# Split fp32r similarities for pairs 2 to 7, and a later load of the fifth expert's gate/up weights

**Profile.** How to read it: one execution, slowest core, us unless ns; L and a number is a source line. 1 busy time by engine, 2 the same in 40 slices (tenths; PEclk the granted TensorE clock), 3 DMA queues, 4 the chain that set the end, 5 groups by cost and what they waited for, 6 DMA issues and landing times.

```text
span 561.9 us, 11872 instructions
## 1 busy us (share of the span) xinstructions
PE 546.0 (97%) x3884; PEld 456.4 (81%) x3884; DVE 415.4 (74%) x866; ACT 234.1 (42%) x415; POOL 322.1 (57%) x320
## 2 busy tenths in 40 slices
PE   8998999999999999999999899999999999999994
PEld 6776788778779779779778678888888888888884
DVE  4888977878877877977966787747866666666664
ACT  3435342555453463363353766133333333333331
POOL 0535493496395396296294383716786556666544
PEclk9999999999999999999999999999999999999998
DMA  7901206306508607605365623666677665666661
GB/s 254 311 15 39 76 2 74 116 24 139 214 2 170 206 2 164 211 1 170 119 270 184 225 88 113 232 218 181 198 170 197 195 186 188 188 195 198 196 180 37
DMA packets 46505, 83.55 MB, mean 149 GB/s; under 512 B 11584, under 2 KB 30528, under 8 KB 46432
## 3 DMA queue, kind: packets, MB, share of 16 engines
q1 hardware_dynamic: 38736, 64.27, 37.3%
q0 software_dynamic: 6048, 15.39, 10.4%
q10 hardware_dynamic: 1664, 3.15, 1.6%
HBM read 60.85 MB, written 22.34 MB: 148 GB/s over the span
## 4 chain that ended last, share of the span: by engine, by line
PE 91%; DVE 3%; POOL 2%; issue 1%; DMA 1%; ACT 1%; POOLq 0%; ACTq 0%; DVEq 0%
PE duo L1660 51%; PE duo L2057 9%; PE duo L1902 6%; PE duo L1716 5%; PE duo L1738 4%; PE duo L2067 3%; PE duo L1906 2%; PE duo L1892 1%; PE duo L1838 1%; PE duo L1946 1%; DMA raw_qk<-L_attn_w_k 1%; PE duo L1796 1%; PE duo L1882 1%; PE duo L1814 1%; PE duo L1676 1%
## 5 line engine op out<-in xcount | busy, mean ns | idle before, releaser
L1660 PE MATMUL duo<-w_gu_hi,xsT 128*128 x320 | 107.7, 399 | 0.0
L1660 PE MATMUL duo<-x1T,wsgu 128*128 128x512 f32 x384 | 93.2, 395 | 0.0
L1660 PEld LDWEIGHTS duo<-x1T,wsgu 128*128 128x128 f32 x384 | 71.0, 188 | 15.6
L935 POOL TENSOR_TENSOR turned<-turned,swapped 128x1024 f32<-128x1024 f32 x16 | 38.5, 2419 | 65.4 <-DVE swapped L1140 65.4
L1076 POOL DMA_INDIRECT out_rows<-of,seat x39 | 39.3, 1009 | 56.4 <-DVE of L1617 54.2
L1660 PEld LDWEIGHTS duo<-w_gu_hi,xsT 128*128 128x128 f32 x320 | 59.7, 188 | 11.5
L1660 PE MATMUL duo<-w_gu,xsT 128*128 x160 | 61.5, 384 | 0.0
L1572 DVE SCALAR_TENSOR_TENSOR eh<-duo,seat,e_act 128x512 f32<-128x512 f32 x38 | 28.5, 751 | 41.0 <-PE duo L1660 37.3
L1149 DVE TENSOR_TENSOR sims<-duo,causal 128x512 f32<-128x512 f32 x64 | 41.2, 685 | 15.2 <-ACT sims L682 15.1
L1067 POOL DMA_INDIRECT xz<-xz_d,seat x39 | 44.9, 1151 | 9.2 <-issue 9.0
L682 ACT ACTIVATE sims<-duo 128x256 f32<-128x256 f32 x64 | 21.1, 381 | 68.7 <-PE duo L1716 68.3
(11 more groups left out here) (194 smaller groups left out, 1280.9 us busy)
## 6 DMA issues: line engine op xcount, KB each, us to landing
dn_rest<-dn_lo_d SPq DMA_DIRECT2D x39, 512.0 KB
w_gu<-L_ffn_gate_up_proj SPq DMA_DIRECT2D x8, 1024.0 KB, 7.5
x_in<-x_t SPq DMA_DIRECT2D x8, 512.0 KB
x_res<-L_attn_x SPq DMA_DIRECT2D x8, 512.0 KB, 4.3
xz_d<-zs SPq DMA_DIRECT2D x8, 512.0 KB
dn_raw<-L_ffn_down_proj SPq DMA_DIRECT2D x8, 512.0 KB
dn_hi_d<-dn_top SPq DMA_DIRECT2D x8, 512.0 KB, 3.4
dn_lo_d<-dn_low SPq DMA_DIRECT2D x8, 512.0 KB
```

Of the source, the lines that this page charges most:

```text
L935: nc.gpsimd.tensor_tensor(turned[:, g, :, :], turned[:, g, :, :], swapped[:, g, :, :], ALU.add)\
L1660: last = mm(out_, left(a, k), right(b, k), start=start and k == 0 and n == 0, stop=stop and k == kt - 1 and n == len(PASSES) - 1)
```

**Timings so far.**

| what | us |
|---|---|
| median of 3 runs | 563.41 (563.34 to 563.79) |
| profiled execution, its own time | 563.67 |
| profiled execution, span | 561.9 |
| TensorE matmul busy | 546.0 (97%) |
| TensorE weight load busy | 456.4 (81%) |
| VectorE busy | 415.4 (74%) |
| GpSimd busy | 322.1 (57%) |
| ScalarE busy | 234.1 (42%) |

**Task.**

```python
q, k, v, g = (x @ w + b for each of the four)      # then eight heads of 32
q = q * cos + multiply_by_i(q) * sin               # k likewise
sim = einsum('bhnd,bhsd->bhns', q, k / sqrt(32)) * decay_mask
ret = einsum('bhns,bhsd->bhnd', sim, v)            # then a norm per head
x = layernorm(x + (silu(g) * ret) @ w_o + b_o)
logits = x @ router_w.T                            # top 1, sigmoid of it
routed = down[e] of (up * silu(gate)) of (x * score)
shared = (silu(x @ shared_gate_w) * (x @ shared_up_w)) @ shared_down_w
x = layernorm(x + shared + routed)
```

**Modification.** For pairs 2 to 7, ScalarE copies each half of `turned` (four heads, queries and keys) to a rounded fp32r tensor `qk_hi`, VectorE subtracts it to get the rest `qk_lo`, and a quad's similarities are three passes of fp32r products that accumulate. Pairs 0 and 1 stay as they were. The memory of `turned`, `cross` and `swapped` is given out a second time, in the same order and sizes, as `qk_lo`, `qk_room` (unused) and `qk_hi`. The load of the fifth expert's gate/up weights moves from step 7, behind the last `turned`, to step 8, behind the last similarities.

```diff
-            turned = p_sb("turned", [P, 2, 2, TOK])
-            cross = p_sb("cross", [P, 2, 2, TOK])
-            swapped = p_sb("swapped", [P, 2, 2, TOK])
+            with ExitStack() as whole:
+                turned = tensors(whole)("turned", [P, 2, 2, TOK])
+                cross = tensors(whole)("cross", [P, 2, 2, TOK])
+                swapped = tensors(whole)("swapped", [P, 2, 2, TOK])
+            qk_lo = p_sb("qk_lo", [P, 2, 2, TOK], F32R)
+            qk_room = p_sb("qk_room", [P, 2, 2, TOK])
+            qk_hi = p_sb("qk_hi", [P, 2, 2, TOK], F32R)
...
+        def split_qk(a):
+            return 2 <= a < PAIRS
...
                     sp.wait_ge(sig.turned_ok, 2 * PAIRS)
                     gate_up_in(3)
-                    gate_up_in(4)
                     gate_up_in(5)
...
                     gate_up_in(7)
                     sp.wait_ge(sig.s_ps, 8 * PAIRS)
                     gate_up_in(2)
+                    gate_up_in(4)
...
+            def qk_high(t, g):
+
+                if split_qk(t):
+                    act.wait_ge(sig.turned_ok, 2 * t + g + 1)
+                    nc.scalar.activation(qk_hi[:, g, :, :], turned[:, g, :, :], ACT.Copy)\
+                        .then_inc(sig.qk_top, 1)
...
-                    gate_act(t, [0] if t == 1 else range(KT))
+                    gate_act(t, [0])
+                    qk_high(t, 0)
+                    if t != 1:
+                        gate_act(t, [1])
...
                     shared_act(f, 0)
+                    qk_high(t, 1)
                     h_high(f, 0)
...
+            def qk_low(t, g):
+
+                if split_qk(t):
+                    dve.wait_ge(sig.qk_top, 2 * (t - 2) + g + 1)
+                    nc.vector.tensor_tensor(qk_lo[:, g, :, :], turned[:, g, :, :], f32(qk_hi[:, g, :, :]),
+                                            ALU.subtract).then_inc(sig.qk_rest, 1)
...
                     variance(a)
+                qk_low(t, 0)
                 if has(t + 1):
                     x_lo(t + 1)
...
                         h_low(f, 0)
+                        qk_low(t, 1)
                         shared_product(f, 1)
                         group_norm(a)
                         h_low(f, 1)
...
+            qk_parts = (qk_hi, qk_lo)
+
             def similarities(a, quad):
 
                 b, g = quad % 2, quad // 2
-                pe.wait_ge(sig.turned_ok, 2 * a + g + 1)
+                if split_qk(a):
+                    pe.wait_ge(sig.qk_rest, 2 * (a - 2) + g + 1)
+                else:
+                    pe.wait_ge(sig.turned_ok, 2 * a + g + 1)
...
                         rows = slice(HD * i, HD * (i + 1))
-                        last = mm(sim_duo(a, j)[:, i % 2, SEQ * kb:SEQ * kb + SEQ - P * kb],
-                                  turned[rows, g, 1, key:key + P], turned[rows, g, 0, key:SEQ * (b + 1)],
-                                  start=True, stop=True)
-                        if kb and i % 2:
-                            last.then_inc(sig.s_ps, 1)
+                        to = sim_duo(a, j)[:, i % 2, SEQ * kb:SEQ * kb + SEQ - P * kb]
+                        if not split_qk(a):
+                            last = mm(to, turned[rows, g, 1, key:key + P], turned[rows, g, 0, key:SEQ * (b + 1)],
+                                      start=True, stop=True)
+                            if kb and i % 2:
+                                last.then_inc(sig.s_ps, 1)
+                        else:
+                            mm(to, qk_parts[0][rows, g, 1, key:key + P], qk_parts[0][rows, g, 0, key:SEQ * (b + 1)],
+                               start=True, stop=False)
+                    if split_qk(a):
+                        for n in (1, 2):
+                            left, right = PASSES[n]
+                            for i in range(4):
+                                j = 2 * quad + i // 2
+                                rows = slice(HD * i, HD * (i + 1))
+                                last = mm(sim_duo(a, j)[:, i % 2, SEQ * kb:SEQ * kb + SEQ - P * kb],
+                                          qk_parts[left][rows, g, 1, key:key + P],
+                                          qk_parts[right][rows, g, 0, key:SEQ * (b + 1)], start=False, stop=n == 2)
+                                if kb and n == 2 and i % 2:
+                                    last.then_inc(sig.s_ps, 1)
```

More of the change, by code:

```diff
@@ L299, in build @@
             swap_ok = new("swap_ok")
+            qk_top = new("qk_top")
+            qk_rest = new("qk_rest")
             v_ps = new("v_ps")
```

**Predicted.** The prediction took TensorE to bound the kernel, busy nearly throughout a step of about 43 us. It summed 563.4 - 1.2 (quads) + 2.4 (stalls) = 564.6, plus a little for weight loads: 565.0 us, between 560.5 and 568.0.

**Effect.** Run time went up by 1.9%.

The kernel became slower: 574.8 us (573.73 to 575.99, 4 runs) against 563.6 us (563.34 to 564.05, 4 runs), a ratio of 1.0194 (95% interval 1.0181 to 1.0207). The profiled execution spans 573.9 us where it spanned 561.9 us before, so 12.0 us are to be found. TensorE's busy time grew by only 3.5 us; the rest is waiting.

What follows compares the result with a forecast made beforehand.

Steps and rivals of the forecast that it cites:

- ScalarE's copies fall into its gaps: ScalarE's copies of the halves of `turned` to `qk_hi`: said to fit its idle time, with no time added to the sum.
- VectorE's second subtraction ends 0.6 us late: In front of shared product 1: 0.2 us slack, 0.4 us stalls TensorE's shared down product in each of six steps, 2.4 us.
- A quad gains 0.05 us: Similarities on TensorE: six rounds of one fp32r stream replace four of two; 0.05 us saved a quad, 1.2 us over 24.
- The 0.4 us added for the start of the more numerous weight loads: TensorE's similarities, 24 weight loads a quad: "a little" added for their start, taking the sum from 564.6 to 565.0 us.
- The later load stays hidden: The fifth expert's load, moved later: said that it should stay hidden, with no time added to the sum.
- The subtraction takes 1.36 us: VectorE's subtractions for the split: each reads 1,024 columns and was said to take about 1.36 us.

**Why the prediction was wrong.**

The prediction said 565.0 us, slower by a little; the kernel took 574.8 us. The direction held, but in the main by luck: the main cause of the measured outcome was not in the sum at all. ScalarE, which works through its list in order, stands in step 2 for 7.11 us at the copy of the second half of the rotated queries and keys (`turned`), because GpSimd completes that half only behind 5.8 us of rstd work in this one step. The hidden layer of the shared expert stands behind the copy, TensorE waits 5.35 us for it, and its clock falls to half, so that 12 products take 5.24 us instead of 3.02. With the split of that half moved behind the hidden layer in step 2 alone, and the same work, the kernel took 568.2 us against 563.19: 5.0 us of loss instead of 11.2.

Point by point:

- **"ScalarE's copies fall into its gaps"**, so that the copies cost nothing: this step failed. It is true in step 5, from which the prediction's rows are taken: both copies there (1.05 and 1.04 us) cost TensorE nothing. It is false in step 2, where GpSimd's list has another order. The trace of the kernel before shows it: GpSimd completes the second half of step 2 at 79.10 us, and ScalarE is through with the operation ahead of the copy's place at 72.59 us. The changed lines are the same in every step; what they wait for is not.
- **VectorE's second subtraction ends 0.6 us late, costs TensorE 0.4 us in each of six steps, 2.4 us in all**: TensorE's wait for the third part of the hidden layer (`hT_lo`) did appear, but at a cost of 0.82 us, in four steps, and by another route. VectorE's *first* subtraction overlaps GpSimd's small variance operation, which takes 1.20 us instead of 0.30. GpSimd's residual sum and its split of an expert's down weights then end 0.9 us later. VectorE's second `hT_lo` ends 0.55 us behind that sum whatever stands ahead of it, and a small product of the seat plan, just ahead of the third `hT_lo`, ends 0.05 us behind that split. With only the first halves split there was no second subtraction at all, TensorE's wait was the same 0.57 us and the kernel took 567.7 us. With only the second halves split, in step 2 at its end, the variance operation was back at 0.30 us, the wait at 0.20 us and the kernel at 565.4 us. With the second halves' split at the end of every step the wait stayed, and the kernel took 571.23 us. The prediction took VectorE's list in the kernel before for work without a gap, but its records hold blocked time: 0.89 us for the second `hT_lo` and 0.68 us for the seat plan's product, which take 0.68 and 0.19 us elsewhere. By these records some 0.7 us of a delay could be taken up there, an estimate. The 0.4 us given to the second subtraction is close to what it costs alone (0.44 us in step 5: the shared down product starts 4.22 us after the rank product instead of 3.78), but it comes by holding GpSimd's sum, which took 2.96 us instead of 2.40, and it does not appear when the first subtraction is there too.
- **A quad gains 0.05 us, between 0 and 0.19, since rounds of 128 columns are held up by their weight loads**: the gain is about 0.02 us (0.86 to 0.84), within the bounds. The rounds of 256 columns are 0.12 us apart; of the rounds of 128 columns one took 0.06 us and the next 0.11, so the reason given is borne out in part. The 0.4 us added for the start of the more numerous weight loads does not show: a quad with them is 0.02 us shorter as a whole.
- **The later load stays hidden**: it does; moved alone it gave a ratio of 1.0005 (0.9995 to 1.0015).
- **The subtraction takes 1.36 us**: it took 1.22 us.

The Trainium skill states the route of the second point, on the page "SBUF — State Buffer", section "Who interferes with whom": a VectorE instruction with two SBUF inputs contends with a GpSimd instruction that reads SBUF; the ports that they share are an exclusive lock, and the order of issue decides which one blocks. The traces agree in both directions: GpSimd's variance operation ends behind VectorE's subtraction (209.49 and 209.34 us), and VectorE's `hT_lo` ends behind GpSimd's residual sum (218.33 and 217.78 us). GpSimd's rstd operations are an exception that the measurement shows: in the kernel before, two VectorE subtractions with both inputs in SBUF took 1.29 us together (200.77 to 202.06 us), where one takes 0.69 us elsewhere, while rstd ran (199.65 to 205.45 us).

What stays open: in the profiled execution the clock also fell to half among the quads of step 8, and the stretch took 1.24 us longer. None of the later traces shows it there, with the quads of that step in fp32r or in fp32, so its cause is not settled. That the seat plan's product passes the delay on in steps 3 to 6 is read from the traces and was not tested by a run.

**What to carry to other kernels.**

Before an operation is put into an in-order list, look in every step, not in a typical one, when its input is complete: a wait there holds all that stands behind it, and on TensorE an idle stretch may be paid a second time through the clock, as here with 5.35 us of waiting and 2.2 us of slower products. An operation of VectorE that reads two SBUF operands also has to be placed against GpSimd's timeline: here it was a short GpSimd operation at the head of a long chain that made the neighbour costly. Three fp32r passes on four row groups gained 0.02 of 0.86 us over fp32, with 256 and 128 columns on the moving side.

**What the runs showed of the hardware.**

Contention between VectorE and GpSimd does not show in these traces as a wait of either engine for the other; it shows as longer records: 1.20 us for a variance operation of 0.30 us, 2.96 us for a sum of 2.40 us, 1.48 and 1.83 us for a subtraction that takes 0.68 us undisturbed. The chain through it is found by comparing ends: the second `hT_lo` ended 0.54 to 0.55 us after GpSimd's sum in step 5 of four kernels whose sums ended at 207.82, 209.32, 210.96 and 217.78 us. Not every overlap counts: beside GpSimd's rstd operations two VectorE subtractions of SBUF operands took 1.29 us together, where one takes 0.69 us elsewhere.

TensorE's granted clock fell to half, 1.2 GHz, within a wait of 5.35 us and was still there 4 us after the work had resumed, so that the wait cost another 2.2 us (5.24 instead of 3.02 us for 12 products). With the wait of that step down to 0.99 us, the clock stayed full.
